# Attention on one core: maxima of two heads in one VectorE operation, scores in three single PSUM banks

**Trace summary.** One profiled execution on the slowest core, in us unless ns is written; L12 is line 12 of the kernel. 1 busy time (PEld: TensorE's weight loads), 2 busy tenths in 40 slices (PEclk: granted clock), 3 DMA queues, 4 the chain that ended last, 5 costly groups with the idle time before them and its releaser, 6 DMA issues. The chain is left out here.

```text
span 2129.4 us, 32992 instructions
## 1 busy us (share of the span) xinstructions
PE 1814.8 (85%) x10302; PEld 920.4 (43%) x10302; DVE 1440.5 (68%) x4017; ACT 931.2 (44%) x1188; POOL 575.5 (27%) x453
## 2 busy tenths in 40 slices
PE   4999998888865783488999999899999998899997
PEld 3444555455554441122322222223222225677776
DVE  7458885599894896488888888788888852212111
ACT  4014432634320343145766676567666673131221
POOL 4000000399885456600101010111011012222221
PEclk7899999899987996578999999899999999999999
DMA  4200000000001447420303030212112006232320
GB/s 149 100 0 0 0 0 0 1 1 0 1 1 56 138 134 161 111 51 1 67 5 55 18 61 12 39 35 45 28 33 39 1 2 223 84 127 82 122 75 14
DMA packets 67036, 110.37 MB, mean 52 GB/s; under 512 B 15384, under 2 KB 50462, under 8 KB 64080
## 3 DMA queue, kind: packets, MB, share of 16 engines
q1 hardware_dynamic: 61520, 97.35, 17.1%
q0 software_dynamic: 5376, 11.27, 1.6%
HBM read 71.71 MB, written 40.18 MB: 53 GB/s over the span
## 5 line engine op out<-in xcount | busy, mean ns | idle before, releaser
L1890 DVE TENSOR_REDUCE at_peak<-at_pM 128x1 f32<-128x512 f32 (+3 forms) x1152 | 705.2, 657 | 151.4 <-PE at_pM L1757 86.0
L1849 ACT ACTIVATE at_prob<-at_pS 128x1024 f32<-128x1024 f32 (+3 forms) x640 | 541.9, 895 | 291.9 <-PE at_pS L1790 290.1
L1790 PE MATMUL at_pS<-op_q,op_k 128*128 128x512 bf16 (+7 forms) x1280 | 322.5, 369 | 4.3 <-ACT at_prob L1849 1.8
L1805 PE MATMUL at_pO<-at_prob,op_v 128*17 128x512 f32 (+3 forms) x2560 | 299.6, 540 | 24.3 <-POOL at_prob L1716 23.7
L1757 PE MATMUL at_pM<-op_k,op_q 64*128 64x512 bf16 (+3 forms) x1280 | 236.2, 374 | 81.8 <-DVE at_peak L1890 49.5
L1716 POOL TENSOR_SCALAR_AFFINE_SELECT at_prob<-at_prob 128x512 f32<-128x512 f32 x128 | 81.5, 637 | 779.7 <-ACT at_prob L1849 779.5
L1757 PEld LDWEIGHTS at_pM<-op_k,op_q 64*128 64x128 bf16 x1280 | 65.1, 94 | 407.9 <-DVE at_peak L1890 341.5
L1790 PEld LDWEIGHTS at_pS<-op_q,op_k 97*128 97x128 bf16 (+1 forms) x1280 | 95.4, 100 | 143.0 <-ACT at_prob L1849 58.0
L2098 PE MATMUL me_pH<-me_xT,ex_w 128*128 128x320 f32 x512 | 141.3, 437 | 0.6 <-DVE me_xT L2147 0.6
L2108 PE MATMUL me_pO<-ex_w,me_h 128*128 128x256 f32 x640 | 139.7, 379 | 0.6 <-ACT me_h L2129 0.6
L2108 PEld LDWEIGHTS me_pO<-ex_w,me_h 128*128 128x128 f32 x640 | 120.9, 190 | 17.3 <-ACT me_h L2129 1.1
(11 more groups left out here) (234 smaller groups left out, 2556.3 us busy)
## 6 DMA issues: line engine op xcount, KB each, us to landing
ex_w<-in_w SPq DMA_DIRECT2D x16, 1024.0 KB, 8.2
split_rows<-pj_parts SPq DMA_DIRECT2D x32, 384.0 KB, 3.3
op_q<-split_rows SPq DMA_DIRECT2D x96, 128.0 KB, 3.7
op_k<-split_rows SPq DMA_DIRECT2D x96, 128.0 KB, 4.1
moe_in<-ss_empty SPq DMA_DIRECT2D x20, 258.0 KB, 4.3
ex_xe<-moe_in SPq DMA_DIRECT2D x8, 645.0 KB, 4.4
v_padded<-pj_vp SPq DMA_DIRECT2D x32, 136.0 KB, 3.0
op_v<-v_padded SPq DMA_DIRECT2D x8, 544.0 KB, 3.7
```

The source lines that it names most:

```text
L1790: last = nc.tensor.matmul(pS[:, pair, odd, r * P:], k[0:ROWS_OF[odd], s, odd, pair, kt * P:(kt + 1) * P], q[0:ROWS_OF[odd], s, odd, pair, ...
L1805: last = nc.tensor.matmul(pO[32 * h:32 * h + VCOLS, r * P:], v[:, s, kt, h * VCOLS:(h + 1) * VCOLS], prob[:, step % RING, h, r * P:], star ...
L1849: nc.scalar.activation(prob[:, step % RING, pair * 2:pair * 2 + 2, r * P:], pS[:, pair, :, r * P:], ACT.Exp, scale=HD ** -0.5).then_inc(p_ ...
L1890: nc.vector.tensor_reduce(peak[:, pairs[0]:pairs[-1] + 1, odd, qs, ch], pM[:, bank, 0:len(pairs) * width].rearrange("p (r k) -> p r k", r= ...
```

**Timings so far.**

| what | value |
|---|---|
| median of 3 runs | 2129.24 us (2125.46 to 2129.44) |
| profiled execution, its own time | 2131.2 us |
| profiled execution, span | 2129.4 us |
| PE busy / share | 1814.8 us / 85% |
| DVE busy / share | 1440.5 us / 68% |
| ACT busy / share | 931.2 us / 44% |
| L1890 DVE maxima, 1,152 | 705.2 us, mean 657 ns |
| L1849 ACT exponentials, 640 | 541.9 us, mean 895 ns |
| L1790 PE scores, 1,280 | 322.5 us |
| L1805 PE values, 2,560 | 299.6 us |
| L1757 PE products for the maxima, 1,280 | 236.2 us |

**Computes.**

```python
scores = jnp.einsum('bhqd,bhkd->bhqk', Q, K)
causal = jnp.triu(jnp.ones((n, n), dtype=bool), k=1)
scores = jnp.where(causal, -jnp.inf, scores)
attn = jax.nn.softmax(scores / jnp.sqrt(jnp.float32(HEAD_DIM)), axis=-1)
ctx = jnp.einsum('bhqk,bhkd->bhqd', attn, V)
```

**Modification.**

`pM` becomes two places of two banks. A unit "U" fills one place, one bank for each of the two heads of a pair, and one reduction reads both banks: 576 reductions for 1,152. `pS` becomes three single banks, each for one head, and each has its own exponential and semaphore step: 1,280 exponentials for 640. `Body.arrange` has other durations, a cost for a change of kind, the GpSimd cut, and a wait before the units of a group whose operands are still to be loaded, so the order of events changes as well. The matmuls themselves stay as they are. The diff, cut:

```diff
-    BANKS = 3
+    PLACES = 2
+    SRING = 3
+    LOAD_STEPS = (4 * TERMS + 2) // 2
...
-    def fill(self, j, u, side):
-        before = self.units_before[j] if j < self.ITEMS else self.per_body + self.units_before[j - self.ITEMS]
-        return 2 * (before + u) + side
+    def number(self, j, u):
+        return u + (self.units_before[j] if j < self.ITEMS else self.per_body + self.units_before[j - self.ITEMS])
...
-        def banks(count):
-            return [(turn + x) % self.BANKS for x in range(count)]
-        while s_next < 2 * n_steps or v_next < n_steps or u_next < len(self.units) or negated or copied:
+        while s_next < HPG * n_steps or v_next < n_steps or u_next < len(self.units) or negated or copied:
             options = []
+            x = turn % self.PLACES
             for j, at in list(negated.items())[:1]:
-                options.append((max(pe, at, bank_at[banks(1)[0]]), 0, "R", j))
+                options.append((max(pe, at, free_at[x]), 0, "R", j))
             for j, at in list(copied.items())[:1]:
-                options.append((max(pe, at, bank_at[banks(1)[0]]), 1, "T", j))
+                options.append((max(pe, at, free_at[x]), 1, "T", j))
             if u_next < len(self.units) and len(negated) < 2:
-                options.append((max([pe] + [bank_at[b] for b in banks(2)]), 2, "U", u_next))
-            if s_next < 2 * n_steps:
-                n, pair = s_next // 2, s_next % 2
+                j, u = self.units[u_next]
+                loaded = (j // QT - 1) * self.PER + self.LOAD_STEPS - 1 if u == 0 and j % QT == 0 and j > 0 else None
+                if loaded is None or loaded in valued:
+                    options.append((max(pe, free_at[x], valued[loaded] + 5.0 if loaded is not None else 0.0), 2, "U", u_next))
+            if s_next < HPG * n_steps:
+                n, h = s_next // HPG, s_next % HPG
                 j = self.item_of[n]
-                if j in row_at and n < v_next + 4 and not (n >= 4 and n - 4 not in valued):
-                    options.append((max(pe, scored_at[pair], row_at[j]), 3, "S", (n, pair)))
-            if v_next < n_steps and 2 * v_next + 1 < s_next:
+                if j in row_at and n < v_next + 4:
+                    options.append((max(pe, scored_at[s_next % self.SRING], row_at[j]), 3, "S", (n, h)))
+            if v_next < n_steps and HPG * v_next + HPG - 1 < s_next:
                 at = made[v_next]
                 if self.steps[v_next][2] == 0:
                     at = max(at, sum_at)
                 options.append((max(pe, at), 4, "V", v_next))
             at, _, kind, what = min(options)
+            at += SWITCH if mode != kind else 0.0
+            mode = kind
+            if kind in "RTU":
+                by, turn = freed_by[x], turn + 1
...
-                two = banks(2)
-                events.append(("U", j, u, [(b, bank_by[b]) for b in two]))
+                events.append(("U", j, u, x, by))
+                freed_by[x] = ("U", j, u)
                 diag = ch == self.place(j)[1]
-                pe = at + len(pairs) * (0.03 + 0.00042 * w + (0.14 if diag else 0.0))
-                for side, b in enumerate(two):
-                    bank_by[b] = ("U", j, u, side)
-                    dve = max(dve, pe + 0.1) + 0.13 + 0.00104 * len(pairs) * w
-                    bank_at[b] = dve
-                turn += 2
+                pe = at + len(pairs) * (0.01 + 0.00042 * w + (0.07 if diag else 0.0))
+                dve = max(dve, pe + POLL) + 0.15 + 0.00105 * 2 * len(pairs) * w
+                free_at[x] = dve
...
-                n, pair = what
-                events.append(("S", n, pair))
-                pe = at + 0.03 + 0.00086 * width(n) + (0.12 if width(n) < BLK or self.steps[n][2] == 4 * self.steps[n][1] else 0.0)
-                act = max(act, pe + 0.1) + 0.19 + 0.00167 * width(n)
-                scored_at[pair] = act
+                n, h = what
+                events.append(("S", n, h))
+                pe = at + 0.005 + 0.00042 * width(n)
+                act = max(act, pe + POLL) + 0.19 + 0.000815 * width(n)
+                scored_at[s_next % self.SRING] = act
                 made[n] = act
+                if h == HPG - 1 and self.steps[n][2] >= 4 * self.steps[n][1]:
+                    pool = max(pool, act + POLL) + 0.64
+                    made[n] = pool + POLL
                 s_next += 1
             else:
                 n = what
                 events.append(("V", n))
-                pe = at + 0.1 + 0.0019 * width(n)
+                pe = at + 0.04 + 0.00168 * width(n)
...
-        pS = c.enter_context(nc.psum_tensor("at_pS", [P, 2, 2, BLK], F32))
-        pM = c.enter_context(nc.psum_tensor("at_pM", [P, BANKS, BLK], F32))
+        pS = c.enter_context(nc.psum_tensor("at_pS", [P, SRING, BLK], F32))
+        pM = c.enter_context(nc.psum_tensor("at_pM", [P, Body.PLACES, 2, BLK], F32))
...
-                def maxima(rnd, b, j, u, places):
+                def maxima(rnd, b, j, u, place, by):
                     s, qt = b.place(j)
                     qs, ch, width, pairs = b.unit(j, u)
                     i = 4 * qt + qs
-                    for _, by in places:
-                        until_free(rnd, b, by)
+                    until_free(rnd, b, by)
                     for x, r in enumerate(pairs):
-                        to = [pM[:, bank, x * width:(x + 1) * width] for bank, _ in places]
+                        to = [pM[:, place, odd, x * width:(x + 1) * width] for odd in range(2)]
...
-                def scores(rnd, b, step, pair):
+                def scores(rnd, b, step, h):
                     s, qt, kt = b.steps[step]
-                    n = rnd * STEPS + step
-                    if kt == 0 and pair == 0:
+                    if kt == 0 and h == 0:
                         j = b.item_of[step]
                         pe.wait_ge(row_in[j % 2], row_landed(rnd, j))
-                    r = max(0, kt - 4 * qt)
-                    pe.wait_ge(p_ok, n * 2 + pair + 1)
-                    for odd in range(2):
-                        last = nc.tensor.matmul(pS[:, pair, odd, r * P:], k[0:ROWS_OF[odd], s, odd, pair, kt * P:(kt + 1) * P],
-                                                q[0:ROWS_OF[odd], s, odd, pair, qt * BLK + r * P:(qt + 1) * BLK], start=True, stop=True)
-                    last.then_inc(s_made, 1)
+                    r, odd, pair = max(0, kt - 4 * qt), h % 2, h // 2
+                    x = step * HPG + h
+                    if x >= SRING:
+                        pe.wait_ge(p_ok, rnd * STEPS * HPG + x - SRING + 1)
+                    elif not b.first:
+                        pe.wait_ge(p_ok, rnd * STEPS * HPG)
+                    nc.tensor.matmul(pS[:, x % SRING, r * P:], k[0:ROWS_OF[odd], s, odd, pair, kt * P:(kt + 1) * P],
+                                     q[0:ROWS_OF[odd], s, odd, pair, qt * BLK + r * P:(qt + 1) * BLK],
+                                     start=True, stop=True).then_inc(s_made, 1)
...
-                act.nop().then_inc(p_ok, 2)
-                def exps(rnd, b, step, pair):
+                def exps(rnd, b, step, h):
                     _, qt, kt = b.steps[step]
                     n = rnd * STEPS + step
                     r = max(0, kt - 4 * qt)
-                    act.wait_ge(s_made, n * 2 + pair + 1)
-                    if pair == 0:
+                    act.wait_ge(s_made, n * HPG + h + 1)
+                    if h == 0:
                         act.wait_ge(pv, n + 1)
-                    nc.scalar.activation(prob[:, step % RING, pair * 2:pair * 2 + 2, r * P:], pS[:, pair, :, r * P:],
+                    nc.scalar.activation(prob[:, step % RING, h, r * P:], pS[:, (step * HPG + h) % SRING, r * P:],
                                          ACT.Exp, scale=HD ** -0.5).then_inc(p_ok, 1)
...
-                    for odd, (bank, _) in enumerate(places):
-                        dve.wait_ge(m_made, fill(rnd, b, j, u, odd) + 1)
-                        nc.vector.tensor_reduce(peak[:, pairs[0]:pairs[-1] + 1, odd, qs, ch],
-                                                pM[:, bank, 0:len(pairs) * width].rearrange("p (r k) -> p r k", r=len(pairs)),
-                                                AX_X, ALU.max).then_inc(m_left, 1)
+                    dve.wait_ge(m_made, 2 * unit_number(rnd, b, j, u) + 2)
+                    nc.vector.tensor_reduce(peak[:, pairs[0]:pairs[-1] + 1, :, qs, ch].rearrange("p r a -> p a r"),
+                                            pM[:, place, :, 0:len(pairs) * width].rearrange("p a (r k) -> p a r k", r=len(pairs)),
+                                            AX_X, ALU.max).then_inc(m_left, 1)
```

More of the change, by code:

```diff
@@ L1509, in unit @@
         return attention_units(self.place(j)[1])[u]
-    def fill(self, j, u, side):
-        before = self.units_before[j] if j < self.ITEMS else self.per_body + self.units_before[j - self.ITEMS]
-        return 2 * (before + u) + side
+    def number(self, j, u):
```

(74 more changed lines are left out.)

4 lines of the change are left out of this document (2 added, 2 removed).

**After the run.** Run time went down by 1.1%.

The kernel after takes 2104.75 us (median of 4 runs, 2102.2 to 2109.0), the kernel before 2129.34 us (4 runs). The ratio is 0.9888, with a 95% interval of 0.9864 to 0.9912: 24.6 us faster.

What follows compares the result with a forecast made beforehand. VectorE's maxima were taken to set the pace from about 856 to 1,775 us. 86 us less work would shorten the phase by 101 us; half, 50, was taken: 2,129 - 50 = 2,079, so 2,080 us, range 2,035 to 2,125.

Steps and rivals of the forecast that it cites:

- Step 1: From about 856 to 1,775 us, halving 1,152 reductions saves VectorE 86 us, shortening the phase 101 us; half, 50, taken.
- Step 2: In the same stretch, 640 more exponentials, 171 ns fixed each, add 109 us to ScalarE, which has room.
- Step 3: TensorE gains slack: banks free with 1.22 us reduction left, not 0.69; scores have two 0.60 us exponentials ahead, not one 1.02.
- The way to slower: TensorE, at 96%, is cut into more pieces: 640 additional scores places cost 0.1 us each, about 2,150 us; slower 0.14.

**Why the prediction had the direction and the range, and twice the gain.**

**What made the kernel faster.** Forecast were 2,080 us, 50 us less; measured were 2104.75 us, 24.6 us less. Two causes have a number. The larger, by an estimate, is that TensorE spends less time at half clock: between 900 and 1750 us the kernel before has 105.6 us at the lower level, the kernel after 37.6 us. That this costs time was shown in the kernel before itself: with two unused score products added in front of each maximum unit of the stretches where only maxima run, half-clock time fell to 27.2 us and the kernel took 2114.8 for 2130.9 us. 16.1 us for 78.4 us of half clock gives 68 x 16.1 / 78.4 = 14 us for the change, an estimate. The other is the merged reduction: with each place read by two reductions again, the kernel after took 2114.9 us, 10.1 us more, at the same 38 us of half clock.

14 + 10 = 24 comes close to 24.6 us, but the account isn't closed. Splitting the reductions again put back only 33.5 of the 66 us of busy time that VectorE had lost, so a further saving of VectorE isn't separated from the 14 us. The 16.1 us is net of the added products, which were busy 42 us. And ScalarE's 52 us more may have taken something back: in the kernel after, 102.5 us less of exponentials bought 9.4 us.

The Trainium skill, page "TensorE: Matmul & The Clock Gate" (section "Terms"), puts the penalty at the throttled time times the missing share, which is half. By that rule 78 us would be worth 39 us, an estimate. The trace agrees that the half level costs time (a product of 384 columns lasted 0.50 us for 0.34), but the run bears out 16 us, net of the work that was added.

**Step 1: VectorE sets the pace, and 86 us less of its work shorten the phase by 101 us, of which half stays.** This is the step that failed, in its size and in the worth that it gave to VectorE's work. 86 us was the fixed part of a reduction, 150 ns from two row means, times 576. The busy time fell by 66 us, from 705.2 to 638.8. Neighbours overlap at their ends, and a mean counts that part twice: 1,152 x 657 ns are 757 us where the busy time is 705, 576 x 1161 ns are 669 us where it is 639. The sum of the means did fall by about 87 us; part of the fixed time had been hidden already. And the work was worth less: 10.1 us for the 33.5 us that the split reductions put back, 0.30 us for 1 us, where the prediction took 50 / 86 = 0.58. That was measured in the kernel after; in the kernel before the merged reduction wasn't tried alone.

VectorE did finish its maxima earlier. In the kernel before:

```profile
1735.12 2.64 DVE L1890 TENSOR_REDUCE at_peak<-at_pM 128x1 f32<-128x512 f32 x4 [0.34 <-PE at_pM L1767]
...
1775.15 0.42 DVE L1915 TENSOR_TENSOR rows<-at_pM,at_inv 128x256 f32<-128x256 f32 x1
```

and in the kernel after:

```profile
1681.49 1.23 DVE L1895 TENSOR_REDUCE at_peak<-at_pM 128x2 f32<-128x1024 f32 x1 [0.30 <-PE at_pM L1772]
...
1747.00 0.42 DVE L1920 TENSOR_TENSOR rows<-at_pM,at_inv 128x256 f32<-128x256 f32 x1
```

The last maximum ends at 1683 us for 1738, the last output at 1747 for 1776. 5 us of either difference lie ahead of attention, whose first maximum starts at 852 for 856 us in these two executions. So 50 us ahead became 23: from the last maximum to the last output it takes 65 us for 38, since more scores and values are left over. The rows of the kernel after show where:

```profile
1075.00:1100.00 25.00, 24.12 (x195) 7.46 (x197) 22.22 (x23) 19.53 (x40) 1.33 (x2) 1.00 0.01 1
1100.00:1125.00 25.00, 20.38 (x134) 5.23 (x128) 6.23 (x8) 17.42 (x40) 3.97 (x7) 0.93 0.00 1
...
1525.00:1550.00 25.00, 20.39 (x124) 4.93 (x125) 4.94 (x6) 16.75 (x38) 3.88 (x6) 0.86 0.01 1
...
1700.00:1725.00 25.00, 21.79 (x138) 5.53 (x145) 0.68 (x2) 21.25 (x48) 3.24 (x5) 1.00 0.00 1
```

After about 1100 and 1525 us VectorE (the third busy time in each line) has run out of the maxima that a round may take ahead, and from 1683 us on it has none at all; there the time is that of scores, exponentials and values. TensorE had waited for VectorE more than for any other engine, 328 us, and yet little of what was taken off VectorE was won.

**Step 2: 109 us more for ScalarE, which has room.** The size was off, the judgement nearly right. The busy time rose by 52 us (541.9 to 594.1), again because exponentials overlap: 1,280 x 540 ns are 691 us, 97 more than the busy time; before, 640 x 895 ns were 573 us, 31 more.

```profile
1086.83 2.59 ACT L1855 ACTIVATE at_prob<-at_pS 128x512 f32<-128x512 f32 x5 [0.65 <-PE at_pS L1797]
...
L1855 ACT ACTIVATE at_prob<-at_pS x5: 591/597/603, 1086.8 to 1088.8; 128x512 f32<-128x512 f32 x5
```

Five exponentials of 591 to 603 ns (shortest, median, longest in the second line) follow one another in 2.59 us: 5 x 597 - 2590 = 395 ns for four overlaps, about 99 ns each. The Trainium skill, page "ScalarE: Activation LUTs" (section "What ACT_TABLE_LOAD costs"), says that activations back to back overlap by about 93 ns; the trace agrees, with about 99 ns. Room there was: the kernel before with an exponential for each head took 2129.6 us for 2129.8. In the kernel after it is not quite free, as 102.5 us less of exponentials made it 9.4 us faster.

**Step 3: TensorE gets more slack from the two places and the three score banks.** Half true. Waits of the weight loads for a maximum bank fell from 328 to 153 us, but those for a score bank rose from 58 to 162 us. The prediction left out what follows from a gap: in the kernel before, around 1087 us, the row of the next query block was ready only after the values of the last, TensorE ran on maxima alone, and its clock halved. The rows of the kernel before hinted at it, with a granted clock of 0.97 from 1150 to 1250 us and one exponential that waited 10.0 us.

**The way to slower, 640 more scores at 0.1 us each,** didn't come at that price. TensorE's busy time between 900 and 1750 us is 784.6 us before and 788.9 after. The scores' own busy time rose from 322.5 to 341.8 us, although the clock was higher (98 of the 1,280 records are missing from the second figure): about 19 us, or 0.03 us for each of the 640, an estimate.

**Direction and range.** The time is faster, as forecast, and lies between 2,035 and 2,125 us. In part that was luck: by the estimates above more than half of the gain comes from TensorE's clock, of which the prediction said nothing, and for half of the VectorE work that it did price the runs show 10.1 us, where it put 50 for the whole.

**What stays open.** The gain belongs to buffers and list together. With the new duration figures, the old banks took 2153.4 us; with the old figures, the new places took 2157.5 us; with the lists exchanged outright, the old operations took 2258.4 us and the new ones 2217.1 us. No run shows how much of the 14 us is owed to the places, the score ring, the wait for a group's loads and the figures one by one, and the 14 us itself is carried over from the kernel before. The clock doesn't explain the slow ones: three of them have 54 to 72 us at half clock, less than the kernel before, and that of 2153.4 us has 137, 31 more, which at the price above are 6 of its 24 us, an estimate. For the 2157.5 us one the 54.9 us wait for GpSimd's cut (10.7 in the kernel after) may be a part of the cause. The rest is not shown.

**What to carry to other kernels.**

Before an engine's work is priced, look at the granted clock of TensorE and at what it does before each fall. In the kernel before, its clock fell to half in stretches in which it only followed VectorE, and even unused products put there paid for themselves (16.1 us). Take the price of one more or one fewer operation from starts of back-to-back ones, not from the mean of a row: worked out from means, the exponentials were to add 109 us, and in busy time they added 52. A static order of events and the buffers it was planned for are one design; change one, plan the other again, and measure, as planning anew is no gain by itself: with the new duration figures the old banks took 23.6 us more.

**What the runs showed that was not expected.**

- Unused matmuls made a kernel faster: 2114.8 for 2130.9 us.
- TensorE needn't be idle for its clock to fall: in the kernel before it was busy 5.43 us of the 10 from 970 us (granted clock 0.92) and 5.99 us of the next 10 (0.50).
- Reductions that follow one another at once overlap at their ends: 1,152 of them took 672 us of busy time where each pair stood together, 705 us where each had its own wait, at row means of 653 and 657 ns.
- A list of events that is good for one set of buffers cost 87 us (new operations with the old list) and 128 us (old operations with the new list) on the other, both against the kernel before.
